# Second layer of a two-layer attention decoder: queries and keys projected for two pairs at once, with centring, masks and residual placed anew

### What is the reference?

```python
def attention(q, k, v, mask):
    scores = jnp.einsum('bhqd,bhkd->bhqk', q, k) / jnp.sqrt(jnp.float32(HD))
    scores = scores * mask - 10000.0 * (1.0 - mask)
    probs = jax.nn.softmax(scores, axis=-1)
    return jnp.einsum('bhqk,bhkd->bhqd', probs, v)
ln_out = layernorm(hidden_states, ln1_s, ln1_b)
qkv = ln_out @ w_qkv + b_qkv
q, k, v = jnp.split(qkv, 3, axis=-1)
ctx = merge_heads(attention(split_heads(q), split_heads(k), split_heads(v), ltor_mask))
x = hidden_states + ctx @ w_ao + b_ao
ln_out = layernorm(x, ln2_s, ln2_b)
q = ln_out @ w_q + b_q
kv = encoder_states @ w_kv + b_kv
k, v = jnp.split(kv, 2, axis=-1)
ctx = merge_heads(attention(split_heads(q), split_heads(k), split_heads(v), cross_mask))
x = x + ctx @ w_co + b_co
ln_out = layernorm(x, ln3_s, ln3_b)
return x + gelu(ln_out @ w1 + b1) @ w2 + b2
```

### What does the change do?

Queries and keys of the self attention, and keys of the cross attention, are projected for two pairs at a time (256 columns in place of 128), one block of heads per step; the queries of the cross attention remain one pair at a time. Tokens and context are transposed and split for two pairs at once where they feed those projections. The centring `(x - mean) * rstd` moves from VectorE to ScalarE, and GpSimd makes its bias `-mean * rstd`. GpSimd adds both mask terms before it does the norm's power, and shifts three quarters of the scores in place of half; the exponentials follow in three parts in place of two. VectorE adds the residual before the first maximum. The bias of the values is multiplied by the output weights once and added to the output bias, so that the copies of the weighted values need none. The `Fori` loops of all engines become Python loops, so that all steps are written out. The core of the diff:

```diff
-        self.xc = sb(name + "_xc", [P, D], F32)
-        self.hh = sb(name + "_hh", [P, cols], F32R)
-        self.kz = sb(name + "_kz", [P, G, 2, 2, S], F32)
+        self.xc = sb(name + "_xc", [P, 1 if cross else 2, D], F32)
+        self.hh = sb(name + "_hh", [P, 1, G, TOK] if cross else [P, 2, G, 2 * TOK], F32R)
+        self.kz = sb(name + "_kz", [P, 2, G, 2, 4, S], F32)
...
+    def qk_parts(i):
+        if i == 0:
+            return [(0, 0), (0, 1)]
+        d, g = (i + 1) // 2, (i + 1) % 2
+        return [(d, g)] if i > 0 and d < ND else []
+    def ck_part(i):
+        return ((i - 1) // 2, (i - 1) % 2) if 1 <= i <= NP else None
...
     GpSimd
+        def norm(o, p):
+            pool.wait_ge(o.done["veps"], p + 1)
+            wait(pool, o.done["xc"], p)
+            nc.gpsimd.tensor_tensor(o.rstd[:], o.veps[:], neghalf[:], ALU.pow).then_inc(o.done["rstd"], 1)
+            pool.wait_ge(o.done["rstd"], p + 1)
+            nc.gpsimd.tensor_scalar(o.nmr[:], o.mv[:, 0:1], o.rstd[:], -1.0, ALU.mult, ALU.mult
+                                    ).then_inc(o.done["nmr"], 1)
...
-            if sm is not None:
+            if pair(sm) is not None:
                 add_mask(0)
-            if f1 is not None:
-                nc.gpsimd.tensor_tensor(o.rstd[:], o.veps[:], neghalf[:], ALU.pow).then_inc(o.done["rstd"], 1)
-            if sm is not None:
                 add_mask(1)
-                part = o.t[:, 0:2].rearrange("p r a k -> p (r a) k")
-                pool.wait_ge(o.done["nmax"], 2 * sm + 1)
-                nc.gpsimd.tensor_tensor(part, part, bc(o.nmax[:, 0:2].rearrange("p r a -> p (r a)"), 2, S), ALU.add
-                                        ).then_inc(o.done["shifted"], 1)
+            for p in norm_pairs(i, o):
+                norm(o, p)
+            if pair(sm) is not None:
+                for j, rows in enumerate((slice(0, 2), slice(2, 3))):
+                    part = o.t[:, rows].rearrange("p r a k -> p (r a) k")
+                    pool.wait_ge(o.done["nmax"], 2 * sm + j + 1)
+                    nc.gpsimd.tensor_tensor(part, part, bc(o.nmax[:, rows].rearrange("p r a -> p (r a)"), 2, S), ALU.add
+                                            ).then_inc(o.done["shifted"], 1)
...
     ScalarE
+        def exp(a, p, j):
+            if j < 2:
+                rows = (slice(0, 2), slice(2, 3))[j]
+                act.wait_ge(a.done["shifted"], 2 * p + j + 1)
+                nc.scalar.activation(a.t[:, rows], a.t[:, rows], ACT.Exp).then_inc(a.done["exp"], 1)
+                return
+            for h in range(2 * G):
+                last = nc.scalar.activation(a.t[:, 3, h], a.t[:, 3, h], ACT.Exp, bias=a.nmax[:, 3, h:h + 1])
+            last.then_inc(a.done["exp"], 1)
+        def centre(o, p):
+            act.wait_ge(o.done["nmr"], p + 1)
+            wait(act, o.done["transposed"], p if o.cross else p // 2)
+            nc.scalar.activation(o.xc[:, 0 if o.cross else p % 2], x1[:, p], ACT.Identity, bias=o.nmr[:], scale=o.rstd[:]
+                                 ).then_inc(o.done["xc"], 1)
...
     VectorE
-                nc.vector.scalar_tensor_tensor(o.xc[:], x1[:, f1], o.mv[:, 0:1], o.rstd[:].broadcast_to([P, D]),
-                                               ALU.subtract, ALU.mult).then_inc(odone["xc"], 1)
...
     TensorE
+        def self_product(m, d, kt, base):
+            cols = slice(m * P, (m + 1) * P)
+            return three(QK[:, base:base + 2 * TOK], wqkv_hi[:, kt, cols], wqkv_lo[:, kt, cols],
+                         SELF.hh[:, d % 2, kt], SELF.hl[:, d % 2, kt], kt)
+        def cross_k(d, g, kt):
+            cols = slice(g * P, (g + 1) * P)
+            return three(QK[:, D:2 * D], wkv_hi[:, kt, cols], wkv_lo[:, kt, cols], ctxh[:, d % 2, kt], ctxl[:, d % 2, kt],
+                         kt)
...
-        in_steps(pe, half, after)
+        for i in range(FIRST, LAST + 1):
+            for stage in halves(i):
+                if i == 1 and stage[0].cross:
+                    pe.wait_ge(s_lo, 7)
+                half(i, *stage)
+            after(i)
```

More of the change, by code:

```diff
@@ L845, in layer1_attentions @@
     s_b, s_bf, s_vz0 = sem("bias_product"), sem("bias_folded"), sem("vz_zeroed")
+    s_bo, s_bof = sem("value_bias_product"), sem("value_bias_folded")
     s_ctx, s_cm, s_ma = sem("ctx_tokens_loaded"), sem("cross_mask_loaded"), sem("cross_mask_term")
+    s_ct, s_cth, s_ctl = sem("ctx_transposed"), sem("ctx_high_copied"), sem("ctx_low_copied")
     s_tick = sem("wait_carrier1")
     s_m2 = sem("mask2_set")
[L850 to L880, removed]
+    ND = NP // 2
+    FIRST, LAST = -1, NP + 3
+    def pair(p):
+        return p if 0 <= p < NP else None
+    def count(n, top=NP):
+        return max(0, min(n, top))
+    def halves(i):
+        yield SELF, CROSS, i, i - 1, i - 2, i - 3, i - 4
+        yield CROSS, SELF, i - 2, i - 3, i + 3, i, i - 1
@@ new lines, in norm_pairs, with self_double, ctx_double @@
+    def norm_pairs(i, o):
+        if o.cross:
+            return [i - 2] if pair(i - 2) is not None else []
+        return [0, 1, 2] if i == FIRST else [i + 3] if pair(i + 3) is not None else []
+    def self_double(i):
+        d = 0 if i == FIRST else (i + 2) // 2 if i % 2 == 0 else None
+        return d if d is not None and 0 <= d < ND else None
+    def ctx_double(i):
+        return (i + 1) // 2 if i % 2 == 1 and (i + 1) // 2 < ND else None
+    def qk_parts(i):
[3 more added lines that the diff above has]
+        return [(d, g)] if i > 0 and d < ND else []
@@ L888, in load @@
             wait(sp, CROSS.done["masked"], 2 * p)
             wait(sp, s_ma, p)
-            sp.dma_start(m_cross[:], cross_mask[bass.ds(p * 2, 2), 0].rearrange("n q k -> (n q) k")).then_inc(s_cm, 16)
-        load(0)
+            sp.dma_start(m_cross[:], cross_mask[p * 2:p * 2 + 2, 0].rearrange("n q k -> (n q) k")).then_inc(s_cm, 16)
+        load_ctx(0)
+        load_ctx(1)
+        load_mask(0)
         w_mlp.load(sp)
-        load(1)
-        with sp.Fori(2, NP) as p:
-            load(p)
+        for d in range(1, ND):
+            load_ctx(2 * d)
+            load_ctx(2 * d + 1)
+            if d >= 2:
+                load_mask(2 * d - 3)
+                load_mask(2 * d - 2)
@@ L897, in _ @@
+        for p in range(2 * ND - 3, NP):
+            load_mask(p)
     @block.gpsimd
@@ L988, in half @@
+        def half(i, a, o, f2, b1, f1, sm, b2):
+            done, bias = a.done, (bias2 if a.cross else bias1)
+            if pair(b1) is not None:
+                exp(a, b1, 1)
+            if pair(b2) is not None:
                 act.wait_ge(o.done["yT"], b2 + 1)
                 wait(act, o.done["o"], b2)
-                for g in range(G):
-                    nc.scalar.activation(o.yh[:, g], Y[:, g * TOK:(g + 1) * TOK], ACT.Identity,
-                                         bias=obias[:, 2 * G + g:2 * G + g + 1]).then_inc(o.done["yh"], 1)
@@ L993, in half @@
-            if f2 is not None:
-                act.wait_ge(done["qk"], f2 + 1)
+                nc.scalar.copy(o.yh[:].rearrange("p g t -> p (g t)"), Y[:, 0:G * TOK]).then_inc(o.done["yh"], 1)
+            if pair(b1) is not None:
+                exp(a, b1, 2)
+            if a.cross and pair(f2) is not None:
+                act.wait_ge(done["q"], f2 + 1)
+                wait(act, done["k"], count(i))
                 wait(act, done["s"], f2)
                 for g in range(G):
-                    nc.scalar.activation(a.qs[:, g], QK[:, g * TOK:(g + 1) * TOK], ACT.Identity, bias=bias[:, g:g + 1],
+                    nc.scalar.activation(a.qs[:, 0, g], QK[:, g * TOK:(g + 1) * TOK], ACT.Identity, bias=bias[:, g:g + 1],
@@ L998, in half @@
                                          scale=SCALE1).then_inc(done["qs"], 1)
-            if b1 is not None:
+            if not a.cross:
+                for d, g in qk_parts(i):
+                    act.wait_ge(done["k"], 2 * d + g + 1)
+                    wait(act, done["s"], 2 * (d - 1))
+                    nc.scalar.activation(a.qs[:, d % 2, g], QK[:, 0:2 * TOK], ACT.Identity,
+                                         bias=bias[:, g:g + 1], scale=SCALE1).then_inc(done["qs"], 1)
+            if pair(b1) is not None:
@@ L1005, in half @@
                                    SP[:, 2 * j:2 * j + 2, HALF:]).then_inc(done["pT"], 1)
[L1006 to L1019, removed]
+            for p in norm_pairs(i, o):
+                centre(o, p)
+            if pair(f2) is not None:
                 act.wait_ge(done["v"], f2 + 1)
@@ L1027, in half @@
                                        ).then_inc(done["vz"], 1)
-        in_steps(act, half, after)
+            if o.cross and pair(f1) is not None:
+                act.wait_ge(o.done["transposed"], f1 + 1)
+                wait(act, o.done["q"], f1)
+                nc.scalar.copy(o.hh[:, 0].rearrange("p k t -> p (k t)"), T[:, 0:G * TOK]).then_inc(o.done["hh"], 1)
+            if a.cross and self_double(i) is not None:
```

(254 more changed lines are left out.)

143 lines of the change are left out of this document (73 added, 70 removed).

### What did one profiled run look like?

One profiled execution on the slowest core, in us unless ns is written; L12 is line 12 of the kernel. 1 busy time (PEld: TensorE's weight loads), 2 busy tenths in 40 slices (PEclk: granted clock), 3 DMA queues, 4 the chain that ended last, 5 costly groups with the idle time before them and its releaser, 6 DMA issues. The chain is left out here.

```text
span 887.7 us, 29905 instructions
## 1 busy us (share of the span) xinstructions
PE 816.5 (92%) x11580; PEld 717.8 (81%) x11580; DVE 590.7 (67%) x1267; ACT 492.5 (55%) x1067; POOL 344.1 (39%) x442
## 2 busy tenths in 40 slices
PE   4899999999999999999975899999999987669998
PEld 3588888888888888888865788888888886569997
DVE  2677777777777777777335688888888854445552
ACT  2355555555555555555414477777777764344552
POOL 3223333442424344342233366656656642210111
PEclk9999999999999999999965799999999985569999
DMA  7111111001111100100030000000000000000001
GB/s 184 38 33 33 33 32 33 15 20 33 33 33 32 33 17 18 33 9 9 8 109 1 7 17 10 9 13 7 9 13 7 16 9 3 1 1 20 18 24 36
DMA packets 31726, 22.42 MB, mean 25 GB/s; under 512 B 13776, under 2 KB 30800, under 8 KB 31632
## 3 DMA queue, kind: packets, MB, share of 16 engines
q1 hardware_dynamic: 28992, 20.51, 8.0%
q10 hardware_dynamic: 2640, 0.53, 0.3%
HBM read 18.67 MB, written 2.10 MB: 23 GB/s over the span
## 5 line engine op out<-in xcount | busy, mean ns | idle before, releaser
L414 DVE TENSOR_REDUCE nmax<-banks 128x4 f32<-128x1024 f32 x128 | 156.5, 1223 | 64.1 <-PE banks L532 64.0
L329 ACT ACTIVATE pt<-banks 128x1024 f32<-128x1024 f32 x128 | 131.1, 1024 | 114.6 <-PE banks L573 114.6
L589 PE MATMUL banks<-vw,pt 128*64 128x65 f32 x4096 | 147.6, 225 | 0.0
L589 PEld LDWEIGHTS banks<-vw,pt 128*64 128x64 f32 x4096 | 129.8, 138 | 17.2 <-ACT pt L329 0.2
L567 PE MATMUL banks<-qh,ch 64*128 64x256 f32 x512 | 91.8, 330 | 0.5 <-ACT pt L329 0.2
L567 PEld LDWEIGHTS banks<-qh,ch 64*128 64x128 f32 x512 | 53.9, 185 | 34.0 <-issue 30.8
L573 PE MATMUL banks<-nm,first_row 64*128 64x256 f32 x512 | 78.7, 279 | 0.0
L571 PE MATMUL banks<-ql,ch 64*128 64x256 f32 x512 | 78.6, 279 | 0.0
L569 PE MATMUL banks<-qh,cl 64*128 64x256 f32 x512 | 78.5, 279 | 0.0
L315 ACT ACTIVATE qh<-banks,qbias 128x512 fp32r<-128x512 f32 x64 | 44.0, 688 | 58.8 <-PE banks L520 58.8
L230 POOL TENSOR_TENSOR rstd<-veps,neghalf 128x2 f32<-128x2 f32 x16 | 11.2, 702 | 151.5 <-DVE veps L398 151.5
(11 more groups left out here) (241 smaller groups left out, 2359.3 us busy)
## 6 DMA issues: line engine op xcount, KB each, us to landing
xd<-in_x SPq DMA_DIRECT2D x32, 128.0 KB, 2.7
cd<-in_ctx SPq DMA_DIRECT2D x32, 128.0 KB, 2.7
xp<-in_x SPq DMA_DIRECT2D x16, 128.0 KB, 2.1
ctx_tokens<-in_ctx SPq DMA_DIRECT2D x16, 128.0 KB, 2.0
w_raw<-in_L_xattn_w SPq DMA_DIRECT2D x2, 1024.0 KB, 7.4
out<-mlp_result SPq DMA_DIRECT2D x8, 256.0 KB, 2.1
nm<-nmaxt SPq DMA_DIRECT2D x64, 4.0 KB
w_qkv_raw<-in_L_xattn_w_qkv SPq DMA_DIRECT2D x1, 768.0 KB, 4.7
```

The source lines that it names most:

```text
L329: nc.scalar.activation(pt[:, slot:slot + 2].rearrange("p e t q -> p e (t q)"), T, ACT.Exp).then_inc(s_exp, 1)
L414: nc.vector.tensor_reduce(out=nmax[:, n, :, j], in_=M.rearrange("p e (t k) -> p e t k", t=QT), op=ALU.max, axis=AX.X, negate=True).then_in ...
L589: last = mm(Y[d % 2][half * 64:half * 64 + 64, at:at + C0 + 1], pt[:, d % 2 * 2 + e, kt, queries:queries + 64], vw[:, p.par, n, kt, 2 * j ...
```

### What were the times without the change?

| what | value |
|---|---|
| median of 3 runs | 884.21 us (884.15 to 884.38) |
| the profiled execution | 889.41 us |
| its span in the profile | 887.7 us |
| TensorE busy | 816.5 us, 92% of the span |
| VectorE busy | 590.7 us, 67% |
| ScalarE busy | 492.5 us, 55% |
| GpSimd busy | 344.1 us, 39% |

### Did it help?

The edit cost 4.5% of the run time.

The kernel after takes 925.26 us (median of 4 runs, 920.26 to 927.62), the kernel before 884.3 us on the same chip: a ratio of 1.045, 95% interval 1.040 to 1.050. The change makes the kernel slower by some 41 us. In the two profiled executions, whose spans are 887.7 and 921.4 us, nearly all of the difference lies in the attention stage of the second layer: from its first norm to the first norm of the MLP it takes 324.2 us before and 357.0 us after.

A forecast was written before the change was run, and what follows sets the result against it. TensorE's instruction stream was taken to set the 16.3 us step, with short waits; a 14.2 us step over 16 steps saves 34 us, the start costs 4: 884.2 - 34 + 4 = 854 us, range 836 to 875.

The forecast's parts named there:

- Shorter projections: TensorE, second layer's attentions: 256-column projections cost nearly what 128-column ones do, saving 1.2 us self plus 0.6 us cross, 1.8 us a step.
- Less work for VectorE, more for GpSimd: Second layer's attentions, per step: VectorE falls from 13.9 to about 12 us without two centrings; GpSimd rises from 10.3 to about 12.3.
- The step that failed: Second layer's attentions: four engines lie near 12 to 13.5 us, waits between them stay, so a step takes 14.2 us.
- the 14.2 us: Expected length of one step in the second layer's attentions, 2.1 us less than the 16.3 us before.
- 34 us less over 16 steps: Second layer's attentions: the total gain expected from 16 steps, each 2.1 us shorter.
- Its 4 us for the start: Start: some 4 us more (estimate) for three normalisations in a row, the folded output bias and longer code.
- The rival that was named: Attention half steps: GpSimd's longer chain makes TensorE wait a few us, clock 0.82, step 18 us, about 912 us; slower 0.11.

### Why was the prediction wrong?

**The main cause.** The change did shorten the engines' work, and at the same time it put a chain on the path: TensorE's weighted values, then its transposes, then ScalarE's four value copies (1.13 us), then the high part of the transposed tokens or context, then VectorE's low part, and only then what TensorE needs for its next half step. TensorE stood idle for 1.25 to 1.5 us by this chain in each half step, against at most 0.4 us in the steady part before. Of the 20 such gaps from 536 to 722 us, 12 were followed within 2 us by a granted clock of 0.50: matmuls that start 0.12 us apart started 0.21 us apart, and a half step that takes 9.1 us at full clock took up to 12.0 us. With the high part ahead of the value copies again, and nothing else changed, the kernel took 877.0 us instead of 925.3; with the transposes ahead of the weighted values too, 868.1 us. In the kernel before, the value copies put ahead of the high part (and of the exponentials behind it) made 995.2 us out of 884.6, with TensorE waiting 1.7 and 2.2 us for the low part.

**How much is the clock.** With each gap filled by ten useless transposes, so that the chain stayed but the clock was 1.00, the kernel after took 896.6 us. Its half steps of 8.0 and 9.1 us are as long as those of the kernel after in which the clock stayed at 1.00, so the filling itself cost next to nothing. So of the 57 us between the kernel after (925.3) and the same with both orders put back (868.1), about 29 us are lost to the low clock and the other 28 us to the gaps themselves: a step takes 17.1 us with the filled gaps and 14.5 us without them, and its two gaps had 2.5 to 2.8 us together. The Trainium skill, "TensorE: Matmul & The Clock Gate", section "Part 1: The HAM clock gate", says that the throttled clock is the default state, which activity lifts, with 1.2 and 2.4 GHz as the two rates. The traces agree: the granted clock of the kernel after goes between 1.00 and 0.50, and with useless matmuls in the gaps it is 1.00 over a step, beside 0.83 without them.

**Shorter projections.** The prediction took 1.8 us a step from TensorE, as a projection of 256 columns costs nearly what one of 128 does. That held in kind: at full clock the 256-column products started 0.12 us apart. In the kernel with both orders put back TensorE was busy for 13.9 to 14.1 us a step instead of 15.4, so 1.4 us less; the term was somewhat too large.

**Less work for VectorE, more for GpSimd.** The prediction had VectorE fall to about 12 us a step and GpSimd rise from 10.3 to 12.3. Measured in the kernel after: 11.3 and 11.5 us. GpSimd's full shift also ran in 1.04 us instead of 1.22. These terms were right in direction, with GpSimd's rise too large.

**The step that failed** is the sentence that the waits between the engines stay and a step takes 14.2 us; a step took 19.4 us, and TensorE's waits grew from at most 0.4 us to 1.25 to 1.5 us in each half step. The prediction added up what each engine does in a step and did not follow who must finish before whom in the new order. The new order could be read in the two kernels before any run: the copy of the high part moved below the value copies, and the transposes below the weighted values. The value copies wait for the weighted values of the pair before, which the old order hid, as the high part did not stand behind them. ScalarE kept to the order in which its instructions are written: in one half step of the kernel after, the high part started at 689.89 us, when the four copies were done, though its transposes had ended at about 689.0 us. The Trainium skill, "PSUM — Partial Sum Buffer", section "Engine vs sequencer instructions", calls the queues of ScalarE, VectorE and GpSimd strict FIFO, and the trace agrees.

**What of the 14.2 us was sound.** With both orders put back, two steps took 14.47 and 14.86 us. Counted between the cross attention's reciprocals, the twelve steps from the first one on took 174.5 us there and 192.8 us in the kernel before, 18 us less. The prediction had 34 us less over 16 steps, 2.1 us each where 1.5 were won. Part of that is in its own sum: it took 1.8 us from TensorE and said that the waits stay, which gives 16.3 - 1.8 = 14.5 us, and not 14.2. Its 4 us for the start were too many for the change as such: from the first norm to the first reciprocal of the cross attention it was 71.0 us before, 75.3 us after and 71.6 us with both orders put back. So the new work in the old orders gained 16.5 us, where the prediction had 30.

**The rival that was named.** The prediction's way to a slower kernel was that TensorE waits in each half step and its clock falls, to about 912 us. The consequence came true, nearly in size; the cause that it named did not, so the size is partly luck. Its price came from a stretch of 19.0 us near the end of the attentions, which is not the length of a step: by the reciprocals the steps there took 16.2 and 20.0 us. As the cause it named GpSimd's longer chain of masks, power, product and shifts. With the first maximum ahead of the residual again, GpSimd's wait for the self attention's maximum fell from 23.2 to 14.2 us in 160 us, while TensorE's wait for the low part stayed (10.0 and 9.9 us) and the kernel took 922.7 us. And with ScalarE's order put back, GpSimd had the same 11.5 us of work in a step, and the step came down to 15.6 us. That rival stood at a chance of 0.11; it should have had more, since the diff moved so many instructions.

### What carries over to other kernels?

When a change moves instructions between blocks of an engine's program, follow the chain that starts the next round of the busiest engine, instruction by instruction in the new order, before adding up busy times: four short copies ahead of one urgent copy cost more here than all the work that was saved. A gap on TensorE is to be priced together with the clock behind it; where the clock falls, look at what TensorE waited for just ahead. And a sum of busy times is a floor for the step, to be reached only if the order leaves no wait on the busiest engine.

### What did the runs show of the hardware that was not expected?

In the kernel after, TensorE's idle gaps of 1.25 to 1.5 us, one in each half step, were followed by the low clock, but not each time: 12 of 20. After the gap that ended at 690.87 us the clock fell; the half step ahead of it had a gap of 1.49 us of its own, which ended at 683.43 us, and ran on at 1.00. So half steps of the same work took 9.1 us or up to 12.0 us. With gaps of at most 0.9 us, as in the kernel after with only ScalarE's order put back, the steady steps stayed at 1.00. Useless work made the kernel faster: ten transposes in each half step of the kernel after took 28.7 us off.
